# A sandwich block on eight cores: rotary tables multiplied ahead into HBM, tensor_reduce over pairs for two small steps, and the norm's turned rows evicted by VectorE

## The diff under test

The rotary tables no longer pass through VectorE. During the outer attention GpSimd multiplies each tile's table by the gains of both layers, and SyncE stores both products in HBM; the inner attention loads the finished `ab`. Two small VectorE operations, the clip of the sums of squares and the join of the two maxima, become a `tensor_reduce` over pairs of neighbouring columns. VectorE in place of ScalarE evicts the eight turned groups of the layer norm, one step after the turn. Some buffers move in the arena, which grows by 512 bytes.

```diff
+    d_ab = [nc.dram_tensor(f"tables{l}", [128, NT * 256], F32, kind="Internal").ap() for l in range(2)]
...
-    i_mxp = [[col(144 + 16 * p + 8 * k, 8) for k in range(2)] for p in range(2)]
+    i_mxp = [col(144 + 16 * p, 16) for p in range(2)]
+    i_ssp = [col(200 + 16 * j, 16) for j in range(2)]
+    def pairs(c, n):
+        return bass.AP(cols, c.offset, [[cols.ap().ap[0][0], 128], [2, n], [1, 2]])
+    def every_other(c, n, k=0):
+        return bass.AP(cols, c.offset + k, [[cols.ap().ap[0][0], 128], [2, n]])
...
                 if (it, p) in HTURNS:
                     g, f = HTURNS[it, p]
                     it_no["h", l, g, f] = len(it_no)
-                    it_done["h", l, g, f] = (iA_T, 1 + sum(v[0] is iA_T for v in it_done.values()))
+                if (it, p - 1) in HTURNS:
+                    it_done[("h", l) + HTURNS[it, p - 1]] = (iV_T, 1 + sum(v[0] is iV_T for v in it_done.values()))
...
+        def load_ab(l, i):                                   # SyncE
+            if l == 0:
+                sp.wait_ge(D_tab, 32 * (i + 1))
+            if l * NT + i >= 2:
+                sp.wait_ge(iG_q, l * NT + i - 1)
+            sp.dma_start(IB[l].ab[i % 2][:], d_ab[l][:, i * 256:(i + 1) * 256]).then_inc(D_ab[i % 2], 16)
+        def load_rot(i):
             if i >= 2:
+                sp.wait_ge(D_tab, 32 * (i - 1))
+            sp.dma_start(o_rot[i % 2][:], dram["rotpk"][:, i * 256:(i + 1) * 256]).then_inc(D_rot[i % 2], 16)
+        def store_ab(i):
+            sp.wait_ge(oG_ab, i + 1)
+            for l, t in enumerate((o_ab, o_rot)):
+                sp.dma_start(d_ab[l][:, i * 256:(i + 1) * 256], t[i % 2][:]).then_inc(D_tab, 16)
...
-            if p == 3 and ok(it + 4) and it + 4 > 1:
-                load_rot(l, it + 4)
+            if p == 1 and ok(it + 3):                        # inner attention
+                load_ab(l, it + 3)
...
+                if p == 1 and ok(it - 1):                    # outer attention
+                    store_ab(it - 1)
+                if p == 4 and ok(it + 1):
+                    load_rot(it + 1)
...
+            if p == 6 and ok(it):                            # GpSimd, outer attention
+                rot = o_rot[it % 2]
+                if it >= 2:
+                    pool.wait_ge(D_tab, 32 * (it - 1))
+                if it == 0:
+                    pool.wait_ge(D_qs, 32)
+                own.mark(pool.tensor_tensor(o_ab[it % 2][:], rot[:], o_qs[0][:], ALU.mult)._wait_ge(
+                    D_rot[it % 2], 16 * (it // 2 + 1)))
+                pool.tensor_tensor(rot[:], rot[:], o_qs[1][:], ALU.mult)._wait_ge(G_self, own.n).then_inc(oG_ab, 1)
...
-            pool.wait_ge(iV_ab, e + 1)                       # rope
+            pool.wait_ge(D_ab[e % 2], 16 * (e // 2 + 1))
...
-            q = (it, p - 1) if p else (it - 1, 7)            # ScalarE, inner attention
-            if q in HTURNS:
-                g, f = HTURNS[q]
-                ln_out(l, g, f, turn_bank("h", l, g, f), iP_T, it_no["h", l, g, f] + 1, iA_T)
...
-            dve.tensor_tensor(out, a, b, ALU.min)._wait_ge(V_self, own.n).then_inc(iV_m, 1)
+            dve.tensor_reduce(out, pairs(both, 2), AX.X, ALU.min)._wait_ge(V_self, own.n).then_inc(iV_m, 1)
...
-            own.mark(dve.tensor_reduce(i_ss[j], per_head(B.sq, 8), AX.X, ALU.add)._wait_ge(iA_sq, 2 * e + j + 1))
-            dve.tensor_scalar_max(i_ss[j], i_ss[j], 1.0e-24)._wait_ge(V_self, own.n).then_inc(iV_ss, 1)
+            if e == 0 and j == 0:
+                for k in range(2):
+                    own.mark(dve.memset(every_other(i_ssp[k], 8, 1), 1.0e-24))
+            own.mark(dve.tensor_reduce(every_other(i_ssp[j], 8), per_head(B.sq, 8), AX.X, ALU.add)._wait_ge(
+                iA_sq, 2 * e + j + 1))
+            dve.tensor_reduce(i_ss[j], pairs(i_ssp[j], 8), AX.X, ALU.max)._wait_ge(V_self, own.n).then_inc(iV_ss, 1)
...
-        def rotation(e):
...
-            dve.tensor_tensor(B.ab[e % 2][:], B.rot[e % 2][:], B.qs[:], ALU.mult)._wait_ge(
-                D_rot[e % 2], 16 * (e // 2 + 1)).then_inc(iV_ab, 1)
...
-            if p == 0 and ok(it + 2):
-                rotation(L + it + 2)
             if p in (2, 4) and ok(it + 2):
                 inner_sums(p // 2 - 1, L + it + 2)
+            q = (it, p - 1) if p else (it - 1, 7)            # VectorE, inner attention
+            if q in HTURNS:
+                g, f = HTURNS[q]
+                dve.wait_ge(iP_T, it_no["h", l, g, f] + 1)
+                for jj in range(2):
+                    j = 2 * f + jj
+                    last = dve.tensor_scalar(FB[l].ln2T[:, j * 1024 + g * 512:j * 1024 + g * 512 + 512],
+                                             turn_bank("h", l, g, f)[:, jj * 512:jj * 512 + 512],
+                                             lng[l][:, j:j + 1], lnb[l][:, j:j + 1], ALU.mult, ALU.add)
+                last.then_inc(iV_T, 1)
```

More of the change, by code:

```diff
@@ L69 @@
 FfnBufs = namedtuple("FfnBufs", "gg ln2T gl w1 h2B w2 ln4")
-InnerBufs = namedtuple("InnerBufs", "wqkv wo khT v qhT xb xT f sq t h ob oT rot ab qs pt p")
+InnerBufs = namedtuple("InnerBufs", "wqkv wo khT v qhT xb xT f sq t h ob oT ab pt p")
 def build():
@@ L122, in build @@
     b1g = [sba(f"b1g{l}_sb", (128, NHT)) for l in range(2)]
-    ARENA = 139264
+    ARENA = 139776
     lo, hi = nc.bump_sbuf(ARENA)
@@ L151, in build, with inner_bufs @@
     o_ao = ar("o_ao", (128, D), F32, 127360)
-    def inner_bufs(l, wqkv, wo, khT, v, qhT, xb, xT, f, sq, t, h, ob, oT, rot, ab, qs, pt, p):
+    o_rot, o_ab = [[ar(f"o_{n}{i}", (128, 256), F32, o + i * 1024) for i in range(2)]
+                   for n, o in (("rot", 131456), ("ab", 133504))]
+    o_qs = [ar(f"o_qs{l}", (128, 256), F32, 135552 + l * 1024) for l in range(2)]
+    def inner_bufs(l, wqkv, wo, khT, v, qhT, xb, xT, f, sq, t, h, ob, oT, ab, pt, p):
         def at(name, cols_, dt, off):
@@ L165, in inner_bufs @@
             ob=at("ob", INNER, BF16, ob), oT=at("oT", INNER, BF16, oT),
-            rot=[at(f"rot{i}", 256, F32, rot + 1024 * i) for i in range(2)],
-            ab=[at(f"ab{i}", 256, F32, ab + 1024 * i) for i in range(2)],
-            qs=at("qs", 256, F32, qs), pt=[at(f"pt{i}", 1280, BF16, pt + 2560 * i) for i in range(3)],
+            ab=[at(f"ab{i}", 256, F32, ab + 1024 * i) for i in range(2)], pt=[at(f"pt{i}", 1280, BF16, pt + 2560 * i) for i in range(3)],
             p=[at(f"p{i}", 1280, BF16, p + 2560 * i) for i in range(3)])
     IB = [inner_bufs(0, wqkv=0, wo=24576, khT=32768, v=40960, xb=49280, xT=51328, f=55936, sq=60032, t=62080,
-                     qhT=66176, h=68224, ab=70272, oT=72320, pt=73728, p=81408, ob=89088, rot=136128, qs=138176),
-          inner_bufs(1, wqkv=90112, wo=114688, xb=122880, xT=124928, f=129536, ab=133632, rot=135680, oT=137728,
-                     h=0, sq=2048, t=4096, khT=8192, qs=16384, qhT=17408, v=19456, pt=27776, p=35456, ob=43136)]
+                     qhT=66176, h=68224, oT=72320, pt=73728, p=81408, ob=89088, ab=137600),
+          inner_bufs(1, wqkv=90112, wo=114688, xb=122880, xT=124928, f=129536, ab=135680, oT=137728,
+                     h=0, sq=2048, t=4096, khT=8192, qhT=17408, v=19456, pt=27776, p=35456, ob=43136)]
     def ffn_bufs(l, ln2T, w1, ln4, h2B, gl, w2):
@@ L246, in build @@
     D_wqkv, D_woi, D_w2, D_w1 = sem("D_wqkv"), sem("D_woi"), sem("D_w2"), [sem(f"D_w1_{i}") for i in range(4)]
-    D_rot = [sem("D_rot_0"), sem("D_rot_1")]
+    D_ab, D_rot = [[sem(f"D_{n}_0"), sem(f"D_{n}_1")] for n in ("ab", "rot")]
+    D_tab, oG_ab = sem("D_tab"), sem("oG_ab")
     D_h2B = [sem("D_h2B_0"), sem("D_h2B_1")]
@@ L261, in build @@
     D_pt = [sem(f"D_pt{i}") for i in range(4)]
-    iV_z, iV_T, iV_m, iV_o, iV_ss, iV_x, iV_ab, iV_c = [
-        sem("iV_" + n) for n in ("z", "T", "m", "o", "ss", "x", "ab", "c")]
+    iV_z, iV_T, iV_m, iV_o, iV_ss, iV_x, iV_c = [
+        sem("iV_" + n) for n in ("z", "T", "m", "o", "ss", "x", "c")]
     iA_xb, iA_T, iA_pj, iA_sq, iA_d, iA_e = [sem("iA_" + n) for n in ("xb", "T", "pj", "sq", "d", "e")]
@@ L429, in sync_program @@
         load_x(1)
-        def load_rot(l, i):
-            if i >= 2:
[L432 to L438, removed]
+        def load_ab(l, i):
[5 more added lines that the diff above has]
+        def load_rot(i):
+            if i >= 2:
+                sp.wait_ge(D_tab, 32 * (i - 1))
[4 more added lines that the diff above has]
+                sp.dma_start(d_ab[l][:, i * 256:(i + 1) * 256], t[i % 2][:]).then_inc(D_tab, 16)
         def shift(l, i):
@@ L501, in sync_program @@
                 sp.dma_start(t[:], dram[n]).then_inc(D_const2, 16)
-        first_rot(0)
+        for l in range(2):
+            sp.dma_start(o_qs[l][:], bass.AP(dram[f"qsrows{l}"].tensor, 0, [[0, 128], [1, 256]])).then_inc(D_qs, 16)
         for it in range(-1, NT + 2):
             for p in range(8):
+                if p == 1 and ok(it - 1):
+                    store_ab(it - 1)
+                if p == 4 and ok(it + 1):
+                    load_rot(it + 1)
```

(10 more changed lines are left out.)

## What the kernel has to compute

```python
# outer: 16 heads of 64, window 256, rmsnorm on q and k
x = x + _layernorm(_L0_attn_ref(_layernorm(x), ...))
# inner: _L0_ffn_ref(_layernorm(x)) = two of these layers
def _layer(x, wqkv, qs, ksc, wo, lg, lb, w1, b1, w2, b2):   # 8 heads of 64, window 512
    h = shift_token(x)
    q, k, v = jnp.split(h @ wqkv, 3, axis=-1)               # then to_heads
    q = l2norm(q) * qs                                      # t / clip(norm(t), 1e-12)
    k = l2norm(k) * ksc
    q, k = rotary_xpos(q, k)   # q*cos*scale + rotate_half(q)*sin*scale; k with 1/scale
    o = local_attention(q, k, v)
    x = x + o @ wo
    h = shift_token(x)
    mu, var = h.mean(-1, keepdims=True), h.var(-1, keepdims=True)
    h = (h - mu) / jnp.sqrt(var + 1e-05) * lg + lb
    a, g = jnp.split(h @ w1 + b1, 2, axis=-1)
    x = x + (a * jax.nn.gelu(g, approximate=False)) @ w2 + b2
    return x
x = x + _layernorm(result of the two layers)
```

## The kernel as it stood

| | |
|---|---|
| time, median of three | 1957.83 us |
| the profiled execution's own time | 1957.03 us |
| its span, slowest core | 1955.5 us (cores 1944.3 to 1955.5) |
| granted TensorE clock, mean | 0.969 to 0.971 |
| PE busy | 1758.4 us (90%) |
| VectorE (DVE) busy | 947.2 us (48%) |
| ScalarE (ACT) busy | 837.6 us (43%) |
| GpSimd (POOL) busy | 806.8 us (41%) |
| chain that ended last | PE 70%, DVE 9%, POOL 8%, DMA 7%, issue 3%, ACT 2% |

### Its profile

How to read it: one execution, slowest core, us unless ns; L and a number is a source line. 1 busy time by engine, 2 the same in 40 slices (tenths; PEclk the granted TensorE clock), 3 DMA queues, 4 the chain that set the end, 5 groups by cost and what they waited for, 6 DMA issues and landing times.

```text
span 1955.5 us, 30961 instructions; the slowest of 8 cores (1944.3 to 1955.5 us)
## 1 busy us (share of the span) xinstructions
PE 1758.4 (90%) x10880; PEld 832.2 (43%) x10880; DVE 947.2 (48%) x1689; ACT 837.6 (43%) x1509; POOL 806.8 (41%) x944
## 2 busy tenths in 40 slices
PE   2699999976788888999999999788889999999997
PEld 1355555533334444444444443334444444444443
DVE  0467777755688882222212212688982222123333
ACT  1477777754468782222011101568782222022211
POOL 2356666648998861110000014998861111012101
PEclk8899999989899999999999999999998999999999
DMA  9945554482575656653034351475566652037612
GB/s 165 214 83 104 106 104 101 99 165 74 91 134 112 122 106 122 124 105 54 1 59 78 53 92 26 84 132 111 123 106 119 125 106 54 22 68 148 146 58 93
DMA packets 329653, 195.02 MB, mean 100 GB/s; under 512 B 285996, under 2 KB 294700, under 8 KB 329312
## 3 DMA queue, kind: packets, MB, share of 16 engines
q0 software_dynamic: 33888, 93.12, 26.6%
q1 hardware_dynamic: 295616, 99.92, 24.9%
HBM read 172.32 MB, written 20.97 MB: 99 GB/s over the span
## 4 chain that ended last, share of the span: by engine, by line
PE 70%; DVE 9%; POOL 8%; DMA 7%; issue 3%; ACT 2%; SPq 0%; POOLq 0%; DVEq 0%; ACTq 0%
PE pX L1045 10%; PE pJ L828 8%; PE pJ L1045 6%; PE pJ L944 5%; PE pJ L1025 4%; PE pJ L1026 4%; PE pX L1025 4%; PE pX L1026 4%; DMA o_pt<-o_p 4%; PE tbf L1026 4%; PE pS L1026 4%; PE pS L1025 4%; PE tr L1025 4%; DMA wkT_bf<-wkT 2%; DVE cols L1355 2%
## 5 line engine op out<-in xcount | busy, mean ns | idle before, releaser
L561 POOL DMA_DIRECT2D w1bf<-w1p x112 | 62.7, 560 | 535.3 <-PE pX L1026 325.1
L944 PE MATMUL pJ<-i_wqkv,i_xT 128*128 128x512 bf16 x768 | 193.1, 397 | 44.2 <-DVE x_sb L1428 13.3
L1045 PE MATMUL pX<-w2bf,geglu 128*128 128x512 bf16 x880 | 201.2, 382 | 0.0
L1495 DVE SCALAR_TENSOR_TENSOR geglu<-pX,b1a_sb,gelu 128x512 bf16<-128x512 f32 x88 | 62.0, 747 | 241.7 <-PE pX L1026 241.7
L1235 ACT ACTIVATE gelu<-pJ,b1g_sb 128x512 f32<-128x512 f32 x88 | 55.7, 684 | 283.6 <-PE pJ L1026 283.6
L1235 ACT ACTIVATE gelu<-pS,b1g_sb 128x512 f32<-128x512 f32 (+1 forms) x88 | 55.7, 683 | 242.6 <-PE pS L1026 220.1
L1025 PE MATMUL pJ<-ln2T,w1bf 128*128 128x512 bf16 x352 | 134.6, 382 | 4.4 <-DVE x_sb L1428 2.3
L1026 PE MATMUL pJ<-ln2T,w1bf 128*128 128x512 bf16 x352 | 134.5, 382 | 0.0
L1025 PE MATMUL pX<-ln2T,w1bf 128*128 128x512 bf16 x352 | 133.4, 379 | 0.0
L1026 PE MATMUL pX<-ln2T,w1bf 128*128 128x512 bf16 x352 | 133.4, 379 | 0.0
L1045 PEld LDWEIGHTS pX<-w2bf,geglu 128*128 128x128 bf16 x880 | 83.7, 98 | 115.2 <-issue 25.6
(11 more groups left out here) (186 smaller groups left out, 3808.5 us busy)
## 6 DMA issues: line engine op xcount, KB each, us to landing
w1bf<-w1p POOLq DMA_DIRECT2D x76, 512.0 KB, 5.3
w2bf<-w POOLq DMA_DIRECT2D x42, 256.0 KB, 6.8
x_scratch<-x_sb POOLq DMA_DIRECT2D x16, 512.0 KB, 3.0
x1b<-x_scratch SPq DMA_DIRECT2D x16, 512.0 KB, 5.4
out<-x_sb SPq DMA_DIRECT2D x15, 512.0 KB, 2.9
h2B<-x_sb SPq DMA_DIRECT2D x32, 224.0 KB, 2.5
x_sb<-x POOLq DMA_DIRECT2D x1, 4096.0 KB, 86.5
i_rot<-rotpk SPq DMA_DIRECT2D x32, 128.0 KB, 2.5
```

The costliest lines, as they stand in the source:

```text
L561: pool.dma_start(FB[l].w1[n % 4][:, a * k:z * k], dram[f"w1p{l}"][ht][:, a * k:z * k]).then_inc(D_w1[n % 4], 16)
L944: last = pe.matmul(ps[:], B.xT[e % 2][:, x:x + 128], B.wqkv[:, o:o + INNER], start=(j == 0), stop=(j == 7))
L1045: last = pe.matmul(ps[:, 0:512], B.gg[0:kw, (ii * NHT + kk) * 128:(ii * NHT + kk) * 128 + 128], B.w2[0:kw, kk * D + n * 512:kk * D + n * 5 ...
L1495: dve.scalar_tensor_tensor(out, HB[ht % 2][v + half][0:ow, :].rearrange("p (t k) -> p t k", t=4), b1a[l][0:ow, ht:ht + 1], B.gl[half][0:ow ...
```

## On the chip

Slower: a run takes 0.9% more time than it did.

The changed kernel takes 1974.44 us against 1957.83 us before, a ratio of 1.009 (95% interval 1.0073 to 1.0107): 0.9% slower, where 1927 us were forecast. The profiled execution took 1981.07 us.

A forecast was written before the change was run, and what follows sets the result against it. The prediction took VectorE as the inner attentions' pace, PE and POOL close behind; -29 us in full tiles, -6 at turned rows, +2 for products and +2 for stores and loads gave about -31 us: 1927 us, range 1909 to 1944.

The forecast's parts named there:

- The tiles with turned rows: Inner-attention tiles where rows are turned: perhaps -6 us more, because banks come free sooner.
- The size of an eviction: VectorE's added evictions, eight groups of two per layer: 419 ns each, 0.84 us a group, 13.4 us in both layers.
- The durations of the reduces: Inner attentions, VectorE's clips (633 ns) and joins (359 ns): as small reduces, an estimated 0.17 us each.
- The gain in a full tile: Inner attentions: VectorE loses 2.4 us per tile, PE's 13.9 us limits; tiles about 14.6 us, 1.25 less; some 23 tiles, -29 us.
- The price of the tables: Outer attention: GpSimd's two 128x256 products, about 1.3 us per tile together; only the last one or two tiles pay, +2 us.
- stores and loads: On SyncE's queue beside the turned weights: may cost +2 us.
- the way to a slower kernel: SyncE, waiting for GpSimd's table, holds up 16 outer tiles by 2.5 us each; inner gain only 10 us: 1988 us; slower 0.06.

## Review

### Why the prediction was wrong

The forecast was 1927 us, 31 us less than before; 1974.44 came, 17 us more. Two steps failed, by about as much each. Some 23 full tiles were to gain 1.25 us each, 29 us, and gained 0.15, some 3.5 us. The tiles with turned rows were to gain 6 us, and the stretches in which they stand lost 17.6.

- **Its direction failed on one step: that VectorE would evict the turned rows to advantage, because the groups cost only 0.84 us of its time and ScalarE's 1.44 us stood on the chain, "because banks come free sooner".** Banks came free later. The eviction was written as the last thing of VectorE's step, behind a join and a norm whose inputs TensorE makes after the turn, and TensorE's q projection waits for the bank. At the place followed on core 4 the eviction began 2.8 us after the turn instead of 0.8 us, TensorE idled 1.8 us instead of 0.2, and at the granted clock of 0.57 that followed eight matmuls took 3.3 us instead of 1.9. The main cause of the measured 0.9% is this place in the order: with the same evictions on the same engine moved ahead of the join the kernel took 1951.71 us (ratio 0.9967) instead of 1974.44, with ScalarE evicting again and the rest of the change kept the ratio was 1.0005, and with that eviction alone, put last, into the kernel before, it became 1.41% slower. How the loss divides between the waits and the clock was not measured. The parts of the inner attentions with turned rows took 321 us before, 339 with the change, 315 with the early eviction and 349 with the late eviction alone.
- The Trainium skill, "TensorE: Matmul & The Clock Gate", section "Architectural detail: the array is 16× 32×32, not 1× 128×128", calls the queues of ScalarE and VectorE strict FIFO. The trace agrees: the turned rows were ready at 612.77 us, and VectorE idled 0.85 us ahead of the turned q and 0.42 us ahead of the join and did not take the eviction, which began at 615.55.
- **The size of an eviction was a small miss.** 533 ns each against the 419 ns taken from a like one: 1.0 us a group instead of 0.84, about 2.6 us of VectorE over sixteen groups.
- **The durations of the reduces were right.** 170 and 157 ns were measured for an estimate of 170. The clip before took from 170 to 2886 ns; as a reduce it takes 169 to 171 in every place. What the reduce avoids is a wait for GpSimd: in the kernel before, over all cores, the 75 clips that began with no GpSimd instruction running took 170 to 172 ns, and those that began during GpSimd's first product of a rotation took 1260 ns (median), most often the rest of that product. On core 4 each of the 35 clips over 300 ns ended 24 to 38 ns after the end of a GpSimd instruction. The Trainium skill, "SBUF — State Buffer", section "SBUF: two separate sides", says that VectorE and GpSimd share a port pair, which VectorE needs in a two-port mode or with two SBUF inputs and which the one that starts first holds for its whole instruction. The waits behind the passes over 128x512 agree with it; its "whole instruction" does not hold for GpSimd's power of 128x8, during which 322 joins began and took 160 to 163 ns.
- **The gain in a full tile failed: 1.25 us were forecast, 0.15 came.** The prediction took VectorE's chain as the pace, rightly, and the busy sums of the others (13.9 us of TensorE, 13.4 of GpSimd) as the next bound, and so 14.6 us per tile. The next bound was no sum but a ring: GpSimd rotates k and q and takes a layer norm's root, ScalarE normalizes and exponentiates and then evicts the next k, GpSimd may rotate again, in 15.69 us. VectorE relieved of 1.7 us a tile by the reduces alone gives 15.69; relieved of its tables too, still 15.69. With the early eviction and GpSimd's power cut from 1.65 to 0.20 us as well, a full tile took 14.52 us and TensorE set the pace, near the 14.6 forecast; with that cut in the kernel before it stayed at 15.49, held by VectorE. Two limits stood 0.2 us apart, and lifting either alone brings little. This step alone put the forecast out of reach: even with the early eviction the kernel took 1951.71 us, above the upper end of the range, 1944.
- **The price of the tables was about right in one place and open in the rest.** The two products, 0.72 us each, were to cost 2 us where the outer attention ends; tile 0 to 1 takes 1.5 us more with the whole change, and 1.3 us more with ScalarE evicting than with the reduces alone. Another 2 us were forecast for stores and loads, and the way to a slower kernel that the prediction named was SyncE, waiting for GpSimd's table, holding up the outer tiles. That did not happen: GpSimd's ninth residual sum of the outer attention began at 317.5 us before and 315.8 us after on the median core. Whether stores and loads cost something at the slowest core was not settled: with ScalarE evicting, the ratio was 1.0005 with the tables in HBM and 0.9977 without, and the intervals overlap.

### What to carry to other kernels

When an eviction moves to another engine, ask what stands ahead of it in that engine's program and what those instructions wait for, above all if the evicted bank gates the producer they wait for; the duration matters less, as an eviction 0.45 us shorter freed its bank 1.6 us later. When the engine that paces a loop is relieved, follow the next engine's whole ring through the others, since busy time per tile is only its lower bound: here GpSimd was busy 13.4 us of a tile, and the ring through it took 15.69 us. Where the mean of a small operation lies far above its shortest time, look at what runs beside it: the clip of eight sums took 170 ns with GpSimd idle, 633 ns on average in a stretch in which GpSimd was busy most of the time, and 170 ns everywhere once it was a reduce.

### What the runs showed of the hardware that had not been expected

- On core 4 of the changed kernel TensorE was busy 9.75 of 12 us, then 2.42 of 4, and idled 1.8 us; in the next 4 us the granted clock was 0.57, and eight matmuls took 3.29 us instead of 1.89. Between tiles 8 and 15 of both layers 16 to 24 of a core's 322 to 336 traced projection matmuls took over 0.6 us in the changed kernel; with the early eviction six of the eight cores had none and two had seven.
- GpSimd's power of 128x8 numbers takes 1.65 us, its multiplication of the same shape 0.20 us; of 128x512 numbers a multiplication takes 1.27 us. The power of eight columns was dearer than a pass over 512.
- VectorE's join of two small operands waited for GpSimd's passes over 128x512, and not for its power: with a pass of the rotation (first product) running at its start it took 474 ns (median of 176), with the power running 160 to 163 ns (all 322).
